# Involution stage: transposes two rows ahead instead of three, one flat TensorE loop over the units

**Profile.** How to read it: one execution, slowest core, us unless ns; L and a number is a source line. 1 busy time by engine, 2 the same in 40 slices (tenths; PEclk the granted TensorE clock), 3 DMA queues, 4 the chain that set the end, 5 groups by cost and what they waited for, 6 DMA issues and landing times. The chain is left out here.

```text
span 3460.8 us, 94615 instructions
## 1 busy us (share of the span) xinstructions
PE 3091.5 (89%) x35984; PEld 2542.3 (73%) x35984; DVE 2396.7 (69%) x4274; ACT 1514.5 (44%) x2549; POOL 1766.4 (51%) x1051
## 2 busy tenths in 40 slices
PE   5999999999999999999993763699889978997998
PEld 4888888888888888888882542577777767776777
DVE  5777777777777777777666772566767676676766
ACT  2112121121211212112113653588878877886887
POOL 3656665556665665666651003255545545554553
PEclk9999999999999999999996776699999999998999
DMA  5002020020200201200007894133434343343332
GB/s 141 19 19 67 19 71 19 19 68 22 60 26 19 68 22 30 56 19 22 19 19 290 338 344 144 45 95 87 132 84 108 90 132 83 93 109 107 106 86 65
DMA packets 132094, 290.91 MB, mean 84 GB/s; under 512 B 28369, under 2 KB 64466, under 8 KB 130770
## 3 DMA queue, kind: packets, MB, share of 16 engines
q1 hardware_dynamic: 112338, 237.76, 24.3%
q10 hardware_dynamic: 18432, 33.56, 2.6%
q0 software_dynamic: 1152, 17.30, 1.2%
HBM read 202.82 MB, written 85.74 MB: 83 GB/s over the span
## 5 line engine op out<-in xcount | busy, mean ns | idle before, releaser
L469 DVE SCALAR_TENSOR_TENSOR prod<-filt,bf,xn 128x512 f32<-128x512 f32 x1024 | 760.6, 748 | 410.4 <-PE filt L531 402.7
L531 PE MATMUL filt<-x_hi,wf_hi 128*128 128x512 f32 x2304 | 908.5, 394 | 4.2 <-POOL x_lo L227 4.2
L531 PE MATMUL filt<-x_hi,wf_lo 128*128 128x512 f32 x2304 | 905.8, 393 | 0.4 <-issue 0.4
L531 PE MATMUL filt<-x_lo,wf_hi 128*128 128x512 f32 x2304 | 898.7, 390 | 0.0
L293 ACT ACTIVATE fu_hi<-fused 128x512 fp32r<-128x512 f32 x128 | 81.0, 632 | 1211.9 <-DVE fused L409 1211.9
L1365 PE MATMUL aps<-r_hi,w2u 128*126 128x352 f32 x1536 | 460.6, 364 | 126.9 <-DVE r_lo L1277 66.8
L245 POOL TENSOR_TENSOR sums<-prod 128x1024 f32<-128x1024 f32 x128 | 308.0, 2407 | 469.7 <-DVE prod L469 469.7
L531 PEld LDWEIGHTS filt<-x_hi,wf_lo 128*128 128x128 f32 x2304 | 433.3, 188 | 98.6
L531 PEld LDWEIGHTS filt<-x_lo,wf_hi 128*128 128x128 f32 x2304 | 433.4, 188 | 97.0
L531 PEld LDWEIGHTS filt<-x_hi,wf_hi 128*128 128x128 f32 x2304 | 433.8, 188 | 94.4 <-issue 5.2
L1218 ACT ACTIVATE cols<-aps,b2u,own 126x352 f32<-126x352 f32 x768 | 443.2, 669 | 109.1 <-DVE cols L1301 109.0
(11 more groups left out here) (139 smaller groups left out, 3674.9 us busy)
## 6 DMA issues: line engine op xcount, KB each, us to landing
xn<-x SPq DMA_DIRECT2D x32, 1024.0 KB, 12.1
y<-ybuf ACTq DMA_DIRECT2D x128, 256.0 KB, 2.0
ys<-y SPq DMA_DIRECT2D x32, 1024.0 KB, 9.8
xs<-x SPq DMA_DIRECT2D x32, 1024.0 KB, 15.6
r<-rb POOLq DMA_DIRECT2D x8, 2112.0 KB, 12.0
r_lo<-r SPq DMA_DIRECT2D x64, 264.0 KB, 5.0
out<-res SPq DMA_DIRECT2D x128, 120.0 KB
xq<-x SPq DMA_DIRECT2D x64, 168.0 KB, 3.2
```

Of the source, the lines that this page charges most:

```text
L469: dve.scalar_tensor_tensor(prod[:, t, k, :].rearrange("p (h w) -> p h w", w=W), filt[:, (t * K0 + k) % RING, :].rearrange("p (h w) -> p h ...
L531: last = pe.matmul(dst, w(t), v(t), start=(n == 0), stop=(n == len(terms) - 1))
```

**Old kernel.**

| | before |
|---|---|
| time, median of 3 runs | 3456.81 us (3451.97 to 3456.83) |
| profiled execution, its time | 3462.61 us |
| profiled execution, its span | 3460.8 us |
| TensorE matmul busy | 3091.5 us (89%) |
| VectorE busy | 2396.7 us (69%) |
| ScalarE busy | 1514.5 us (44%) |
| GpSimd busy | 1766.4 us (51%) |
| mean granted TensorE clock | 0.952 |

**Reference program.**

```python
r  = relu(bn(einsum('bchw,oc->bohw', x, w1) + b1))          # 128 features
wm = einsum('bchw,oc->bohw', r, w2) + b2                     # 16 * 49 weights per pixel
wm = wm.reshape(b, 16, 1, 49, h, w)
xu = _unfold(x, 7).reshape(b, 16, 16, 49, h, w)
out = (wm * xu + eps).sum(axis=3)
# x = x + out, x group-normalised ahead of the layer
```

**Change tried.** The ring of transposed rows has three slots instead of four, and so transposes run two rows ahead of the products: none stand between the taps and the first products. TensorE's nested loop over t and p becomes one loop over 32 units. It waits for its features against a count by unit rather than by pair of images, and so VectorE adds 24 to that semaphore in every unit that brings no new images.

```diff
-        RING_T = 4
+        RING_T = 3
...
                         if isinstance(u, int) and u == 0 and k + AHEAD < POS:
                             split(0, k + AHEAD)
+                    if after and not new_images(after):
+                        dve.sem_inc(r_lo_done, POS)
                     for c in range(len(WRAP_AT), RING_T):
                         wrap(u, c)
...
-                def unit(t, p):
-                    u = t * PAIRS + p
+                def unit(u):
                     pe.wait_ge(w2_in, u * 16 + 16)
                     for k in range(POS):
 
-                        pe.wait_ge(r_lo_done, t * POS + (k + 1))
+                        pe.wait_ge(r_lo_done, u * POS + (k + 1))
                         taps(u, k)
...
-                with pe.Fori(0, B // 2) as t:
-                    with nc.Fori(0, PAIRS, engines=[pe.engine], hint_back_edge=True, head_slot={pe.engine: 0}) as p:
-                        unit(t, p)
+                with nc.Fori(0, UNITS, engines=[pe.engine], hint_back_edge=True, head_slot={pe.engine: 0}) as u:
+                    unit(u)
```

**After the run.** The edit saved 1.2% of the run time.

The kernel takes 3414.75 us (median of 4 runs, 3410.89 to 3416.8) against 3456.82 us: 42.1 us less, a ratio of 0.9877 (95% interval 0.9861 to 0.9892). The span of the profiled execution fell from 3460.8 to 3415.0 us. The profiled execution of the kernel before was 5.8 us slower than the median of its runs, so what two traces differ by is a few us more than what the medians differ by.

The account below looks back on a forecast made before the run. Units without new images were taken as bound by TensorE, ScalarE and VectorE in turn. Gains of 11 us (ring), 10 us (boundaries) and 6 us (smaller gaps) made 27 us: 3430 us forecast, range 3410 to 3447 us.

Parts of the forecast that it names:

- The loop's ends, put at 16 us: Three outer boundaries of TensorE's loop go: 10 us for issue before taps, 6 us for smaller gaps behind them.
- smaller issue gaps in the pass behind a boundary: Gaps in TensorE's pass behind each boundary, as one of 0.91 us, partly go: some 2 us each, 6 us.
- The ring, put at 11 us: Between taps and products: without transposes there, products begin 1.5 us sooner; 0.4 us kept for each of 28 units.
- What ScalarE takes back: The 1.43 us piece stands closer ahead of last copies; four pieces (3.10 us) run into the next unit's evacuations.
- VectorE's credit … costs nothing that TensorE waits for.: VectorE's semaphore addition comes after its last evacuation in a unit and costs TensorE no waiting.
- The way to the other side: Transposes or products wait about 0.2 us a row for ScalarE's copies: 50 us, about 3480 us; slower 0.06.

**Why the prediction was right or wrong.**

**The main cause.** Two gains came together. TensorE's flat loop alone, with the ring left at four slots, took 25.5 us off 3455.85 us, since no pair of images then ends in a stop of TensorE of about 8 us, with a slow pass behind it; the ring of three slots alone, in the nested loop, took 23.8 us off, since products begin sooner in every unit. Together they took 42.1 us and not 49.3: put behind the flat loop, the ring was worth 15.6 us (3430.31 to 3414.75). In the traces most of this overlap lies around the new images, and the rest in the first two units. Around the new images the ring took 5.0 us off the unit that loads them and the two units behind it, taken together, while the loop was nested, and 2.5 us with the loop flat; in an ordinary unit it took 0.43 and 0.40 us. About a third of that difference goes with the clock, which in the kernel before was 0.60 and 0.51 in the first taps of two of the second units behind (38.0 us each, where the third took 36.74 us at the full clock); what the rest is was not tested.

A loss goes with the flat loop, with either ring: the way its waits are counted made each ordinary unit 0.22 to 0.25 us longer. With other counts the changed kernel took 3404.04 us, 49.8 us less than the kernel before measured beside it.

**Time and direction.** 3430 us was forecast, 3410 to 3447; 3414.75 us came out. The forecast sum was 27 us; 42 were measured. The direction and the places were right, and two terms were too small.

**The loop's ends, put at 16 us.** The mechanism held: each end of the inner loop stopped TensorE for some 8 us (7.3, 7.9 and 8.2 us; the forecast took the longest for all three), and VectorE's splitting covered part of it. What an end itself costs was well sized: with the flat loop alone the gap behind the last product shrank by 7.5 us, the first products of the next unit began 3.8 us later behind its first tap, and 3.7 us were left where 3.3 had been forecast. The term was too small all the same, as the flat loop alone measured 25.5 us although it also lengthened the ordinary units. The step that failed was the size of "smaller issue gaps in the pass behind a boundary", put at 2 us each from one row of 0.91 us. In the pass behind one boundary six gaps stood, 0.91 + 0.49 + 0.49 + 0.39 + 0.70 + 1.77 = 4.75 us, and the product phase there took 23.1 to 24.1 us; with the flat loop alone it took the 17.9 us of other units. That is 5.7 us for each of three passes, 17 us and not 6. The price of an end with no splits to cover it was measured: with the loop nested as 8 passes of 4 units, each of four such ends cost 13.5 us, 7.2 in the unit that ends and 6.3 in the one behind. Of the 6.3 us, 1.4 are its first twelve matmuls of taps, which ran behind the stop at a granted clock of 0.50, from 2346.5 to 2350.5 us (3.68 us for 2.28); the forecast had no such term. The gaps go with packets of the instruction queue (q8): nine go with every end (143 in all with seven ends, 106 with three, 80 with none), six of them in the 22 us that hold the six gaps, each 2.3 to 2.8 us ahead of the end of one, and none in the ordinary units that follow. What the packets bring no run shows; that TensorE's code came in again with them was the author's estimate, from the nine packets and from branches at the ends of 3.85 us at their longest. The flat loop's own back edge, over the 1728 matmuls and weight loads of a unit, took 0.22 us, and from 2290 to 3400 us no packet of q8 came.

**The ring, put at 11 us.** For an ordinary unit, 0.4 us was forecast; alone the ring gave 0.43 us (36.78 to 36.35), and products began 1.57 us sooner behind the first tap, where 1.5 had been forecast. The term was still too small, because it priced all units like ordinary ones. In a unit that loads new images the ring gave 3.0 us: there ScalarE, between two copies, waits for the features to land, and in the kernel before the first products stood behind the transposes that wait for those copies (a wait of 3.7 us at its longest); with two rows ahead they are done before that wait.

**What ScalarE takes back.** The forecast had the 1.43 us piece hold up the last row's copies. It does: the last products wait 0.34 us for them, and with five sixths of the piece left out the ordinary unit fell by 0.40 us. The second half of this step, that ScalarE's four later pieces run into the next unit's evacuations, was wrong in effect. The pieces end just when VectorE's first evacuation ends (2653.20 and about 2653.1 us), and ScalarE began its own 0.68 us behind VectorE's in the kernel before and in the changed one alike: what was taken back was its 0.65 us of spare time, and nothing more.

**"VectorE's credit … costs nothing that TensorE waits for."** The credit itself cost nothing: the kernel with other counts keeps it and has units of 36.36 us, as the ring alone has. But counting by unit did cost. The count that a tap wants of the features became the same number that the fourth tap behind it wants of ScalarE's evacuations (tap k waits for `u * POS + (k + 1)` of the features and for `u * POS + (k - APS + 1)` of the evacuations, with APS = 4). In the traces of the kernels with equal counts, the changed one and the one with the flat loop alone, that second wait stands 640 times as an instruction of its own, 51 ns each, ahead of the tap's weight load, and no register operation stands on its line. In the traces of those whose counts differ, the kernel before, the one with the ring alone and the one with counts higher by 100, it stands there not once as an instruction of its own, and 640 register operations do. In the trace of the changed kernel the load begins 0.077 us after that instruction does, and 0.114 us after the end of the evacuation it waits for, where in the kernel before it begins 0.051 us after. With the loop alone this made ordinary units 0.22 us longer; in the changed kernel it ate 0.25 of the 0.43 us, 5 us over the 20 ordinary units. Changing only the numbers waited for gave back those 0.25 us a unit, and 7.7 us in the median, each kernel taken against the one before that was measured beside it (10.7 us as the times stand); a part of that was in the units around the new images (2.3 us in the three pairs).

**The way to the other side** did not come: inside the product loop a row took 1.9 us as before, and only the last row's products waited for copies.

**What to carry to other kernels.**

A gap called issue that is as long as several instructions and stands at each end of an inner loop was a price per end here (7.3 to 8.2 us each in the kernel before); count the smaller gaps in the whole pass behind it too (4.75 us here), and look at the packets of the instruction queue (nine with each end here). A change in what is waited for changed here how the wait is built (640 times an instruction of its own, 51 ns, where there had been none): when two counts become equal, or are no longer, see in the trace whether a wait has become one. Look at the granted clock behind a stop, too (0.50 in the first taps here). And when two parts of a change do not add up, run each alone before one of them is called small: in the sum of both, the ring looked worth 0.17 us a unit and was worth 0.43.

**What the runs showed of the hardware.**

An end of TensorE's inner loop cost 13.5 us where nothing lay over it, and 6.3 us of that came in the unit behind. Behind one such end 3.3 us were issue gaps of 0.16 to 0.95 us, and 1.4 us went in first taps at a lower granted clock (0.52 of full speed from 2346.5 to 2351 us). In the changed kernel the loop's back edge went with 0.31 to 0.39 us of issue, and from 2290 to 3400 us the queue q8 instruction had no packet.

The wait for a bank that stood as an instruction of its own took 51 ns, and the weight load behind it began 77 ns after its start, 114 ns after the end of the evacuation waited for; without that instruction the load began 51 ns after the evacuation. In the 24 taps of a unit, with four banks of `aps`, this added up to 0.22 to 0.25 us.
